# A four-layer graph network on one core: another first product, two maxima through TensorE, spills from SyncE's queue, square roots on GpSimd

## The edit

- Products 3 and 4 change places in `ORDER` and in ScalarE's copies; the waits go with them, and the projection stands in product 4.
- Both maxima go through TensorE: transpose, VectorE's maximum along the free axis, and a matmul by the constant -0.5 that brings it back to all partitions.
- The raw spills are issued from SyncE's queue, not GpSimd's, and GpSimd's `load_partials` stands behind the three `remove_diagonal`.
- In the load stage the Newton iteration of eleven instructions is one power on GpSimd.
- ScalarE's `copy_pooled(3 + b)` goes ahead of `t_high_both(b - 1)`.
- In layer 3 the diagonals of step i + 1 are written at the end of step i.
- TensorE waits for the unit of the sums before chunk 3, and VectorE multiplies the weights of the projections once the maxima are back.

```diff
-ORDER = (3, 4, 7, 2, 1, 5, 6)
+ORDER = (4, 3, 7, 2, 1, 5, 6)
 ...
@@ sync
+            def spill_raw(c):
+                sp.wait_ge(diag_removed, 2 * c + 2)
+                sp.dma_start(s_dram[3 - 1, c], quarter(c, 0, 0)).then_inc(spilled[3, c], 16)
+                sp.dma_start(s_dram[4 - 1, c], quarter(c, 1, 1)).then_inc(spilled[4, c], 16)
+                for b, (side, half) in enumerate(((0, 1), (1, 0))):
+                    sp.dma_start(raw_dram[c, b], quarter(c, side, half)).then_inc(raw_spilled[c], 16)
+
+            spill_raw(0)
             for i in range(NC):
                 for s in range(2):
                     if i < NC - 1 or s == 0:
                         store_x(0, i, s)
                     if i < NC - 1:
                         load_x(0, i + 1, s)
+                    if i == 0 and s == 0:
+                        spill_raw(1)
@@ gpsimd
-            pool.wait_ge(wmax_part_made, 1)
-            pool.partition_all_reduce(wmax[:, 0:1], wmax_part[:, 0:1], P,
-                                      bass.bass_isa.ReduceOp.max).then_inc(wmax_made, 1)
+            def rsqrt_pair(i):
+                used = slice(0 if i > 0 else 2, 4 if i < T // 2 else 2)
+                pool.wait_ge(pair_var_made, i + 1)
+                pool.tensor_tensor(root[:, used], radicand[:, used], power[:, used], ALU.pow).then_inc(pair_root_made, 1)
+
+            rsqrt_pair(0)
             for j in range(T):
 ...
+                if j % 2:
+                    rsqrt_pair(j // 2 + 1)
                 if j == T - 1:
                     pool.wait_ge(deg_made, 1)
-                    pool.tensor_tensor(dinv[:, :], deg[:, :], power[:, :], ALU.pow).then_inc(dinv_made, 1)
-                    pool.wait_ge(maxes_part_made, 2)
-                    pool.partition_all_reduce(maxes[:, :], maxes_part[:, :], P, bass.bass_isa.ReduceOp.max) \
-                        .then_inc(maxes_made, 1)
+                    pool.tensor_tensor(dinv[:, :], deg[:, :], power[:, 0:T], ALU.pow).then_inc(dinv_made, 1)
 ...
-            load_partials(STREAMED)
             for ch in range(STREAMED):
                 remove_diagonal(ch)
-                if ch == 1:
-                    spill_raw(0)
+            load_partials(STREAMED)
             rsqrt(0)
             add_partials(3)
             remove_diagonal(3)
-            spill_raw(1)
@@ tensor
+            pe.wait_ge(wmax_part_made, 1)
+            nc.tensor.transpose(partial_bank[0:1, 0:P], wmax_part[:, 0:1], ident[:, :]).then_inc(wmax_turned, 1)
+            pe.wait_ge(power_made, 1)
+            pe.wait_ge(wmax_row_made, 1)
+            nc.tensor.matmul(wmax_all[:, :], power[0:1, :], maxes_row[0:1, 0:1], start=True, stop=True).then_inc(wmax_made, 1)
 ...
+                    if j == T - 2:
+                        pe.wait_ge(maxes_part_made, 2)
+                        nc.tensor.transpose(input_bank[0:4, 0:P], maxes_part[:, :], ident[:, :]).then_inc(maxes_turned, 1)
+            pe.wait_ge(maxes_diag_made, 1)
+            nc.tensor.matmul(maxes_all[:, :], power[0:4, :], maxes_diag[0:4, :], start=True, stop=True).then_inc(maxes_made, 1)
 ...
                 if ch == STREAMED:
                     pe.wait_ge(partial_copied, len(units))
+                    pe.wait_ge(pooled_unit_made, 2)
 ...
                 if k == 6:
-                    pe.wait_ge(sum_copied, 3 * g_ + 1)
+                    pe.wait_ge(sum_copied, 3 * g_ + 2)
 ...
                 elif k == 4:
-                    pe.wait_ge(sum_copied, 3 * (g_ - 1) + 2)
+                    pe.wait_ge(sum_copied, 3 * (g_ - 1) + 1)
                 else:
                     pe.wait_ge(sum_made, summed(g_ - 1, {7: 1, 2: 4, 1: 4, 5: 6, 3: 7}[k]))
@@ scalar
                 bend(2 * b)
+                if b < 2:
+                    copy_pooled(3 + b)
                 if b > 0:
                     t_high_both(b - 1)
-                if b < 2:
-                    copy_pooled(3 + b)
 ...
+                copy_sum(g_, 4)
                 copy_sum(g_, 3)
-                copy_sum(g_, 4)
@@ vector
-            def newton(dst, src, a, b):
-                after(V.tensor_scalar(a.bitcast(I32), src.bitcast(I32), 1, None, ALU.logical_shift_right))
-                after(V.tensor_scalar(dst.bitcast(I32), a.bitcast(I32), -1.0, float(0x5f3759df),
-                                      ALU.mult, ALU.add))
-                for _ in range(3):
-                    after(V.tensor_tensor(a, dst, dst, ALU.mult))
-                    after(V.scalar_tensor_tensor(b, a, -0.5, src, ALU.mult, ALU.mult))
-                    after(V.scalar_tensor_tensor(dst, b, 1.5, dst, ALU.add, ALU.mult))
 ...
+                last.then_inc(pair_var_made, 1)
 ...
-                newton(root[:, used], radicand[:, used], newton_a[:, used], newton_b[:, used])
+                dve.wait_ge(pair_root_made, i + 1)
 ...
+            dve.wait_ge(wmax_turned, 1)
+            V.tensor_reduce(maxes_row[0:1, :], partial_bank[0:1, 0:P], AX.X, ALU.max).then_inc(wmax_row_made, 1)
             dve.wait_ge(wmax_made, 1)
 ...
+            dve.wait_ge(maxes_turned, 1)
+            after(V.tensor_reduce(maxes_row[0:4, :], input_bank[0:4, 0:P], AX.X, ALU.max))
+            V.tensor_scalar(maxes_diag[0:4, :], ident[0:4, 0:4], maxes_row[0:4, 0:1], None, ALU.mult).then_inc(maxes_diag_made, 1)
+            dve.wait_ge(maxes_made, 1)
+            V.tensor_scalar(w_unit[:, 0, :], maxes_all[:, 0:3], -2.0 * 2.0 ** -14, 1e-30, ALU.mult, ALU.max)
+            V.tensor_scalar(pooled_unit[:, 0:1], maxes_all[:, 3:4], -4.0, 2.0, ALU.mult, ALU.add).then_inc(pooled_unit_made, 1)
+            dve.wait_ge(pooled_unit_made, 1)
+            V.reciprocal(pooled_unit[:, 1:2], pooled_unit[:, 0:1]).then_inc(pooled_unit_made, 1)
 ...
-                    if layer == 3 and i > 0:
-                        make_diags(i)
                     dve.wait_ge(product_done, product_at(layer, i, 7) + 1)
-                    dve.wait_ge(sum_copied, 3 * g_ + 2)
+                    dve.wait_ge(sum_copied, 3 * g_ + 1)
 ...
                     low(g_, 0, 0, sum_11)
+                    if layer == 3 and i < NC - 1:
+                        make_diags(i + 1)
                     low(g_, 1, 0, sum_21)
```

More of the change, by code:

```diff
@@ L205, in build @@
         deg = sb("deg", [P, T], F32)
-        deg_bits = sb("deg_bits", [P, T], I32)
         deg_odd = sb("deg_odd", [P, T], F32)
@@ L215, in build @@
         maxes_part = sb("maxes_part", [P, 4], F32)
-        maxes = sb("maxes", [P, 4], F32)
+        maxes_row = sb("maxes_row", [P, 1], F32)
+        maxes_diag = sb("maxes_diag", [P, 4], F32)
         w_unit = sb("w_unit", [P, 2, 3], F32)
@@ L221, in build @@
         radicand = sb("radicand", [P, CT], F32)
-        power = sb("power", [P, T], F32)
+        power = sb("power", [P, P], F32)
         tiny = sb("tiny", [P, 1], F32)
@@ L227, in build @@
         ln_bias = sb("ln_bias", [P, CT], F32)
-        newton_a = sb("newton_a", [P, T], F32)
-        newton_b = sb("newton_b", [P, T], F32)
+        deg_bits = deg_even[:, 1, :].bitcast(I32)
         bank = [ctx.enter_context(nc.psum_tensor(f"bank{k}", [P, CHUNK], F32)) for k in range(8)]
@@ L244, in build @@
         partial_bank, input_bank = bank[6], bank[7]
+        wmax_all = partial_bank[:, P:P + 1]
+        maxes_all = input_bank[:, P:P + 4]
         def columns(ch, j):
@@ L267, in build @@
         wmax_part_made = sem("wmax_part_made")
+        wmax_turned = sem("wmax_turned")
+        wmax_row_made = sem("wmax_row_made")
         wmax_made = sem("wmax_made")
+        power_made = sem("power_made")
         diag_added = sem("diag_added")
@@ L280, in build @@
         maxes_part_made = sem("maxes_part_made")
+        maxes_turned = sem("maxes_turned")
+        maxes_diag_made = sem("maxes_diag_made")
         maxes_made = sem("maxes_made")
@@ L286, in build @@
         dinv_made = sem("dinv_made")
+        pair_var_made = sem("pair_var_made")
+        pair_root_made = sem("pair_root_made")
         deg_made = sem("deg_made")
@@ L369, in _ @@
                         sp.dma_start(w_in_raw[:, i], w.rearrange("(k p) n -> p k n", p=P)).then_inc(w_in_loaded, 16)
-                if k == 1:
+                if k == 2:
                     sp.dma_start(x_pairs[:, 1], x_in_pairs[1]).then_inc(x_pair_in[1], 16)
@@ L468, in _ @@
             pool.memset(ident[:, :], 0.0).then_inc(pool_step, 1)
-            pool.memset(power[:, :], -0.5)
+            pool.memset(power[:, :], -0.5).then_inc(power_made, 1)
             pool.memset(tiny[:, :], TINY).then_inc(tiny_made, 1)
@@ L524, in spill @@
                 pool.dma_start(s_dram[k - 1, c], rows).then_inc(spilled[k, c], 16)
[L526 to L532, removed]
             def spill_plain(c):
@@ L832, in _ @@
                             pe.wait_ge(t_lo, 6 * step_of(layer, NC - 1) + T_TURN[k])
-                        if k == 3 or k == 6:
-                            product(layer, i, k, range(0, 9 if k == 3 else 11), True, False)
-                            if k == 3:
```

(29 more changed lines are left out.)

## What the kernel has to compute

```python
deg = jnp.maximum((adj != 0).astype(jnp.float32).sum(-1), 1.0)
h = relu(layernorm(x))
A = adj + I; d = rsqrt(A.sum(1))                      # layer 0
x = x + leaky_relu((A * d[:, None] * d[None, :]) @ concat(h[:2048] @ wr, h[2048:] @ wd) + b0)
h = relu(layernorm(x)); s = adj.sum(1) ** -0.5        # layer 1
x = x + ((s[:, None] * adj * s[None, :]) @ h) @ W1.T + b1
h = relu(layernorm(x)); A = adj + I; d = A.sum(0) ** -0.5      # layer 2
x = x + tanh(((d[:, None] * A * d[None, :]) @ h) @ W2.T + b2)
h = relu(layernorm(x)); r = rsqrt(deg)                # layer 3
x = x + relu(((r * (adj + I) * r) @ h + h) @ W3 + b3)
```

## Baseline

| | |
|---|---|
| median of 3 runs | 1004.29 us |
| profiled execution | 1002.93 us, span 1001.1 us |
| TensorE busy | 928.1 us (93%) |
| VectorE, ScalarE, GpSimd busy | 515.8, 322.3, 175.7 us |
| TensorE's mean granted clock | 0.985 |
| TensorE in the chain that ended last | 77% (DMA 7%, VectorE 7%, no visible wait 4%, ScalarE 3%, GpSimd 2%) |

### Its profile

One profiled execution on the slowest core, in us unless ns is written; L12 is line 12 of the kernel. 1 busy time (PEld: TensorE's weight loads), 2 busy tenths in 40 slices (PEclk: granted clock), 3 DMA queues, 4 the chain that ended last, 5 costly groups with the idle time before them and its releaser, 6 DMA issues.

```text
span 1001.1 us, 12340 instructions
## 1 busy us (share of the span) xinstructions
PE 928.1 (93%) x4832; PEld 468.8 (47%) x4832; DVE 515.8 (52%) x1208; ACT 322.3 (32%) x439; POOL 175.7 (18%) x202
## 2 busy tenths in 40 slices
PE   1789999999688999999999999999999989999896
PEld 1445555544344444454545454544454554544544
DVE  5555555536786766667656345463727250321314
ACT  5677777632443313122123122131403110100001
POOL 1011101026334101010111022121311122121100
PEclk9989999999798999999999999999999999999999
DMA  9999999946764584644272366453631546354421
GB/s 362 357 363 388 379 372 359 335 151 218 299 221 172 166 348 160 254 150 186 68 271 103 132 250 228 147 193 144 222 137 64 212 172 226 127 178 159 138 73 43
DMA packets 64826, 213.40 MB, mean 213 GB/s; under 512 B 4352, under 2 KB 43008, under 8 KB 44288
## 3 DMA queue, kind: packets, MB, share of 16 engines
q1 hardware_dynamic: 54752, 170.14, 47.4%
q0 software_dynamic: 6208, 38.80, 9.7%
q10 hardware_dynamic: 3808, 3.67, 1.1%
HBM read 159.65 MB, written 52.95 MB: 212 GB/s over the span
## 4 chain that ended last, share of the span: by engine, by line
PE 77%; DMA 7%; DVE 7%; issue 4%; ACT 3%; POOL 2%; SPq 0%; DVEq 0%; POOLq 0%; ACTq 0%
PE bank L791 57%; PE bank L655 11%; PE bank L741 6%; DMA arena<-in_adj 5%; ACT field L863 2%; PE bank L801 1%; DMA raw_blocks<-field 1%; PE bank L648 1%; DVE arena L1164 1%; DVE arena L1243 1%; DMA field<-s_slabs 1%; PE bank L639 1%; POOL dinv L488 1%; DVE arena L1178 0%; DVE stats L1023 0%
## 5 line engine op out<-in xcount | busy, mean ns | idle before, releaser
L791 PE MATMUL bank<-field 128*128 128x512 fp8e4 x2688 | 590.1, 379 | 10.9 <-DVE arena L1243 7.8
L791 PEld LDWEIGHTS bank<-field 128*128 128x128 f16 x2688 | 261.2, 98 | 319.1 <-issue 14.8
L655 PE MATMUL bank<-field 128*128 128x512 fp8e4 x1024 | 234.5, 388 | 0.0
L655 PEld LDWEIGHTS bank<-field 128*128 128x128 f16 x1024 | 102.4, 100 | 118.4 <-issue 9.9
L1243 DVE TENSOR_TENSOR arena<-bank,arena 128x512 f32<-128x512 f32 x48 | 33.2, 691 | 206.2 <-PE bank L801 99.5
L863 ACT ACTIVATE field<-arena,tiny 128x2048 fp8e4<-128x2048 f32 x64 | 127.9, 1999 | 32.6 <-DMA arena<-in_adj 32.4
L956 ACT ACTIVATE arena<-arena,pooled_unit 128x512 f16<-128x512 f32 x48 | 33.3, 718 | 179.3 <-DVE arena L1243 114.9
L950 ACT COPY arena<-bank 128x512 f32<-128x512 f32 x36 | 20.5, 586 | 214.9 <-PE bank L801 133.2
L916 ACT ACTIVATE arena<-arena,ln_bias,ln_scale 128x256 f32<-128x256 f32 x96 | 49.8, 589 | 77.1 <-DVE ln_bias L1192 71.3
L1248 DVE SCALAR_TENSOR_TENSOR arena<-arena,pooled_unit 128x512 f16<-128x512 f32 x48 | 36.0, 770 | 66.4 <-ACT arena L956 66.4
L741 PE MATMUL bank<-slots,arena 128*128 128x256 f16 x576 | 67.0, 273 | 1.0 <-DVE arena L1248 1.0
(11 more groups left out here) (109 smaller groups left out, 602.3 us busy)
## 6 DMA issues: line engine op xcount, KB each, us to landing
arena<-in_adj SPq DMA_DIRECT2D x64, 1024.0 KB, 7.0
field<-s_slabs SPq DMA_DIRECT2D x60, 1024.0 KB, 4.8
s_slabs<-field POOLq DMA_DIRECT2D x28, 1024.0 KB, 5.3
x_between_layers<-arena SPq DMA_DIRECT2D x24, 512.0 KB, 3.4
arena<-x_between_layers SPq DMA_DIRECT2D x24, 512.0 KB, 5.5
arena<-in_x SPq DMA_DIRECT2D x8, 512.0 KB, 4.3
raw_blocks<-field POOLq DMA_DIRECT2D x4, 1024.0 KB, 13.9
field<-raw_blocks SPq DMA_DIRECT2D x4, 1024.0 KB, 6.5
```

What stands on the lines that cost most here:

```text
L655: done = nc.tensor.matmul(bank_[:, :], g[:, j, s, c * P:(c + 1) * P], columns(ch, j), start=(first and s == 0), stop=(last and s == 1))
L791: done = nc.tensor.matmul(bank[BANK_OF[k]][:, :], t_at(layer, b)[:, T_PLACE[k], q, h, :], rhs[:, CHUNKS[layer - 1][b] * CT + q, :], start= ...
```

## A guess before measuring

TensorE was taken to bound layers 1 to 3, the GpSimd, VectorE and ScalarE chain the stage behind the load: 9.6 + 5.4 + 15 + 1 = 31 us off 1004.3, 2 us kept for new waits, so 975 us, range 968 to 984.

## Timing with the edit

Change in run time: -2.6%.

The kernel after takes 978.63 us (median of 4 runs, 975.20 to 980.81) against 1004.62 us before (4 runs, 1003.66 to 1005.11): a ratio of 0.9739, 95% interval 0.9705 to 0.9773, or 26 us less. The profiled execution is one of the longer ones, 980.36 us; its span is 978.6 us against 1001.1, so the two traces hold 22.5 us of the 26.

What follows compares the result with a forecast made beforehand.

Steps and rivals of the forecast that it cites:

- The starts of the steps: Layers 1 to 3: at eleven starts product 3 waits 0.87 us for VectorE's last sum; product 4 first saves 9.6 us.
- The diagonals of layer 3: Layer 3: the first product waits 1.80 us for the diagonals; written a step ahead, they give back 5.4 us.
- The stall of GpSimd: Behind the load stage: GpSimd stands still 7.46 us around the all-reduce, read as its cost, delaying the raw spill.
- The spill was to start near 222 us: Behind the load stage: without the stall the raw spill starts near 222 us instead of 239.81 us.
- 15 of TensorE's 18.3 us of waits behind the load stage: Four TensorE waits total 18.3 us; 15 us come back, the earlier copy_pooled(4) included, as VectorE's work keeps some.
- The load stage was to win 1 us: Load stage: Newton chain of 2.0 us becomes a power of 1.02 us; won once, 1 us, as TensorE becomes the bound.
- The first maximum: Load stage: it comes while the load is bound by DMA, so changing it is worth nothing.
- The 2 us kept for new waits at the joints: Allowance of 2 us for new waits at the joints, taking the forecast from 973.3 to 975 us.
- The way to the other side: Spills in SyncE's queue delay x by 13 us each, VectorE waits for maxima: 26 us lost, 1007 us; slower 0.02.

## Review

### Why the prediction was right in its time and wrong in two of its terms

The forecast was 975 us in a range of 968 to 984, and faster; the kernel takes 978.63 us, 26 us less than before. **The main cause is that TensorE no longer waits inside and at the starts of the steps of layers 1 to 3**, but for 0.68 us at one of them. With the new order of the products alone the kernel took 992.94 us (ratio 0.9892), with the early diagonals alone 996.72 us (0.9930), and with everything except these two 996.61 us (0.9933). In the two traces 17.35 of the 22.5 us lie in the steps, two thirds of the 26 us of the medians. The second cause is that GpSimd no longer stands still around its all-reduce, worth about 6 us. The stretch ahead of the steps is called the joint here: from the first transpose of the sums of layer 0 (chunk 0) to the end of TensorE's last wait ahead of layer 1, 95.73 us before and 89.16 us after.

- *The starts of the steps, forecast at eleven times 0.87 us, 9.6 us.* Product 3, first in a step, waited for VectorE's sum of product 6, with which it shares a bank; product 4 has a bank of its own. Right in mechanism, small in size: the new order alone took 11.63 us out of the steps. The wait of 0.87 us stands at nine of the eleven starts, not at all of them, but a step became 1.04 us shorter, since 28 matmuls in one piece take 6.04 us where 10 and 18 with a stop between took 2.17 and 4.04. At the starts of layers 2 and 3 the waits were 0.83 and 1.95 us, and 0.99 and 1.27 us were won. That the operands of the projection inside the product would be there in time held at ten starts and failed at that of layer 3, where TensorE now waits 0.68 us for VectorE.
- *The diagonals of layer 3, forecast at 5.4 us.* Right: three times 1.97 us, 5.9 us, with nothing changed but their place. They are written while TensorE is in the last product of the step before, and no projection waits for them.
- *The stall of GpSimd was read as a cost of the all-reduce.* Right. With the second all-reduce put back into the kernel after, GpSimd again stood for 6.93 us ahead of its next compute instruction, and the kernel took 984.93 us, about 6 us more. The forecast took the raw spill for the path of this cost; with the all-reduce back VectorE's first operand of layer 1 came only 2.1 us later, counted from the last input product, and ScalarE's copy of chunk 4, held up by the late partial loads, 6.74 us later. The Trainium skill, GPSIMD Engine Reference, section Instruction dispatch, says that the first call of a freshly loaded kernel pays about 6 us for loading its code, with no instruction in the profile to show for it. The trace agrees in size ahead of the all-reduce (5.82 us with nothing visible) and adds a second stand of 6.93 us behind it, ahead of the ordinary instruction. It was not paid only once: in the kernel before the second all-reduce of the program again had 6.07 us ahead of it.
- *The spill was to start near 222 us.* It starts at 226.18 us, as TensorE ends the products of the load stage only at 223.8 us; enough, since from then on nothing waits for it.
- *15 of TensorE's 18.3 us of waits behind the load stage were to come back.* These are its waits for the sums of layer 0, chunk by chunk. This step failed. The joint gave 6.57 us, and 11.1 us of TensorE's waits are left. The long wait of 9.2 us did go, and a new one of 4.9 us stands a chunk later, at 277.8 us. What sets the end there is the chain of VectorE and ScalarE through the chunks: from 230 to 296 us VectorE is busy for 54.18 of 66 us and between its instructions waits for ScalarE's. The chain that ended last runs almost wholly through these two from 251.86 to 294.3 us. The 2.23 us behind them have no name in the chain; in GpSimd's timeline its two additions for this chunk stand there, from 293.96 to 296.44 us:

```profile
251.86 1.07 ACT arena L919 x2
252.94 0.96 ACT field L954
253.92 2.26 DVE field L1237
256.20 2.01 DVE field L1240
...
260.10 1.23 DVE arena L1201
261.35 1.42 DVE stats L1037 x4
263.28 1.66 DVE arena L1185 x4
264.96 1.06 ACT arena L926
...
293.24 1.08 ACT arena L919 x2
294.32 2.23 issue
296.54 1.94 PE bank L720 x8
```

  It starts about 7 us earlier than before (VectorE's first operand of layer 1 is begun at 246.15 us, not at 253.07), and of that 5.15 us are left at the end of TensorE's last wait (316.12 us, not 321.27). The copy of chunk 4, put ahead of the conversions, took a wait off TensorE and won nothing: with it put back behind the conversions TensorE waited 12.7 us instead of 11.1, the joint ended 1.06 us earlier, and the time was 978.56 us.
- *The load stage was to win 1 us.* Not seen. The operand of a pair does come 1.1 us sooner with the power, but with Newton's iteration back on VectorE the time could not be told from the kernel after's (980.86 us, ratio 0.9778 against 0.9739, the intervals overlap), and one execution's load stage ends up to 3.4 us before another's with the same instructions. The first maximum was put at nothing; TensorE waits 3.9 and 0.5 us for it near the start, and the last input product starts 0.25 us later than before, which is within the same spread. No run takes it alone.
- *The 2 us kept for new waits at the joints.* There is such a cost, 1.17 us: the last maximum is brought back by TensorE only behind the stream, and chunk 3 waits for the unit that VectorE makes from it. With the all-reduce back, this stretch has 17.28 us again instead of 18.46.
- *The way to the other side*, spills that hold up the stores and loads of `x` in one queue, is there but lies just under the chain: a store of `x` behind the second spill takes up to 11.8 us to land, and the load that follows it lands about 1 us before VectorE wants it. With the copy of chunk 4 put back, which freed VectorE 3.3 us earlier, VectorE waited 1.98 us for GpSimd's power and then 0.68 us for that load, and all but 1.1 us of the 3.3 was lost.

So the forecast for the steps was 2.4 us too low, and that for what lies ahead of them some 9 us too high: 16 us less the 2 us kept, against 5.2 us in the two traces. That the median came as near as 3.6 us is partly luck: the two errors have opposite signs, and the spread of the runs adds to it, as the profiled execution after was 1.7 us over its median and the one before 1.7 us under. What stays open is the part of the queue: the move of the raw spill to SyncE, and the place of the partial loads behind the diagonals, were not run alone. With only the second all-reduce put back the ratio was 0.9819, what the order and the diagonals give together (0.9822), so apart from the all-reduce the changes ahead of the steps show no gain of their own; the intervals leave room for a few us.

### What to carry to other kernels

A wait that comes back at each start of a step is a safe term: count the starts and add the restart of the matmuls to it. A wait of TensorE in a stage where VectorE is busy for four fifths of the time is not a safe one: before it is put down as a gain, follow what VectorE and ScalarE must still do up to the end of the stage, because an earlier copy only moves the wait. And a short call of a library function on GpSimd is not priced by its own duration: look at the idle time on both sides of it, and at what waits behind. Here 0.39 us of all-reduce with 12.75 us of idle time around it cost the kernel about 6 us.

### What the runs showed of the hardware

- An all-reduce over partitions shows as 0.39 us on GpSimd. Behind the load stage it had 5.8 us (kernel after with the all-reduce back) and 6.1 us (kernel before) ahead of it, and 6.9 and 7.6 us ahead of the next compute instruction, with nothing in the profile; transfers were issued from GpSimd between the two. At the first all-reduce of the kernel before, 10.4 us stood behind it.
- VectorE's subtraction of 128 x 1024 elements for the first block took 1.23 us in the kernel before, where GpSimd was idle, and 2.25 us in the kernel after, where the earlier copy had let GpSimd's additions (252.59 to 255.1 us) fall beside it. The Trainium skill, GPSIMD Engine Reference, section Specifications, has GpSimd share VectorE's interfaces to SBUF and names VectorE's instructions with two inputs from SBUF among those that contend; the two durations agree with that. With the copy put back the same subtraction took 1.23 us again. The next instruction of VectorE took 2.00 us in the kernel after and 0.69 us with the copy put back. These 1.02 and 1.31 us, and 0.93 us by which ScalarE's conversion started later behind the copy, make up the 3.3 us that the earlier copy cost the chain.
- A power of 128 x 32 elements took 5.44 us on GpSimd, one of 128 x 4 took 1.03 us (median 1.04 us of 24, the longest 3.02), one of 128 x 2 took 0.71 us.
- At the end of a wait of 0.87 us TensorE's 18 matmuls took 4.04 us, and 3.88 us without the wait: 0.16 us for the restart.
